# Setup of an attention and expert kernel: when the mask is converted and spread, and how many warming matmuls run

### What does this kernel compute?

```python
q = (query @ Wq.T).reshape(batch, seq, N_HEADS, HEAD_DIM)
k = (key @ Wk.T).reshape(batch, seq, N_HEADS, HEAD_DIM)
weights = jnp.einsum('bqhd,bkhd->bhqk', q, k) * scale
reweight = jnp.where(positional_mask, jnp.float32(0.0), neg_inf)
weights = weights + reweight[:, None, None, :]
causal = jnp.triu(jnp.full((seq, seq), neg_inf), k=1)
weights = jax.nn.softmax(weights + causal, axis=-1)
out = jnp.einsum('bhqk,bkhd->bqhd', weights, v).reshape(batch, seq, -1)
x = x + out @ Wo.T + bo        # then layer norm and the experts:
route = top 2 of sigmoid(x @ gate_w.T), normalised, times 2.5
routed = sum over experts of route * (silu(x @ w_gate) * (x @ w_up)) @ w_down
```

### What was edited?

Five edits. The conversion of the mask on VectorE moves from the start of its program to behind both halves of the centring. The first spread matmul moves on TensorE from ahead of the product of weights to between the fourth and the fifth key projection, and uses bank 4 for bank 0. VectorE's first `spread_out` moves behind the four `m_low`. TensorE waits for it later (ahead of the second group's projections), and ScalarE waits for the conversion before it writes over the mask's bytes. Twelve warming matmuls run for eight.

```diff
-    WARM_UP = 8
+    WARM_UP = 12
...
-        spread_mask = [bank[0], bank[0], bank[1], bank[2]]
+        spread_mask = [bank[4], bank[0], bank[1], bank[2]]
...
@@ TensorE
-            pe.wait_ge(consts_made, 2)
-            pe.wait_ge(mask_neg_made, 1)
-            spread_mask_rows(0)
             for half in range(2):
                 pe.wait_ge(wk_in[half], 16)
                 pe.wait_ge(wq_made, half + 1)
                 two_banks(bank[4:8], 2 * half, wk_s, wq_c, m_done)
             pe.wait_ge(ct_lo_made, 1)
-            pe.wait_ge(mask_made, 1)
             for j in range(8):
                 if j % 4 == 0:
                     pe.wait_ge(m_lo_made, j // 2 + 2)
+                if j == 4:
+                    pe.wait_ge(consts_made, 2)
+                    pe.wait_ge(mask_neg_made, 1)
+                    spread_mask_rows(0)
                 at_least(pe, keys_copied, j - 3)
                 project_keys(0, j, bank[j % 4])
...
             pe.wait_ge(ct_lo_made, 2)
+            pe.wait_ge(mask_made, 1)
             for j in range(4):
                 project_keys(1, j, first_key_bank[j])
@@ ScalarE
             misc = bank[6]
+            act.wait_ge(mask_neg_made, 1)
             for j in range(8):
                 keys_out(0, 0, j, bank[j % 4])
@@ VectorE
-            dve.wait_ge(mask_in, 16)
-            nc.vector.tensor_scalar(mask_neg, mask_u8, -1.0, -MASKED, ALU.add, ALU.mult
-                                    ).then_inc(mask_neg_made, 1)
...
             centre_wq(0)
+            centre_wq(1)
+            dve.wait_ge(mask_in, 16)
+            nc.vector.tensor_scalar(mask_neg, mask_u8, -1.0, -MASKED, ALU.add, ALU.mult
+                                    ).then_inc(mask_neg_made, 1)
+            for c in range(4):
+                m_low(c)
             dve.wait_ge(consts_made, 4)
             spread_out(0)
-            centre_wq(1)
-            for c in range(4):
-                m_low(c)
             dve.wait_ge(x_first_in, 16)
             statistics(0, (0, 1))
```

### Where does the old version spend its time?

How to read it: one execution, slowest core, us unless ns; L and a number is a source line. 1 busy time by engine, 2 the same in 40 slices (tenths; PEclk the granted TensorE clock), 3 DMA queues, 4 the chain that set the end, 5 groups by cost and what they waited for, 6 DMA issues and landing times.

```text
span 562.0 us, 11119 instructions
## 1 busy us (share of the span) xinstructions
PE 529.4 (94%) x3388; PEld 420.3 (75%) x3388; DVE 454.1 (81%) x1062; ACT 327.0 (58%) x599; POOL 319.0 (57%) x314
## 2 busy tenths in 40 slices
PE   7989999999999999999999984898999999999996
PEld 4767787887887887877878854786878777787774
DVE  5699887887888878878878888669797797977865
ACT  2657666666656756756666654534645546455463
POOL 2646657647647656656666644635645556455551
PEclk9999999999999999999999998799999999999999
DMA  8041011011001101101100300000000000000001
GB/s 256 18 149 38 2 38 39 6 33 37 17 20 37 32 5 37 37 0 37 37 0 28 119 1 1 1 1 1 0 20 0 19 19 0 19 0 19 19 0 39
DMA packets 10502, 16.62 MB, mean 30 GB/s; under 512 B 1714, under 2 KB 5874, under 8 KB 10354
## 3 DMA queue, kind: packets, MB, share of 16 engines
q1 hardware_dynamic: 9840, 15.05, 8.5%
q10 hardware_dynamic: 642, 1.32, 0.7%
HBM read 14.27 MB, written 2.10 MB: 29 GB/s over the span
## 4 chain that ended last, share of the span: by engine, by line
PE 70%; DVE 17%; issue 6%; ACT 3%; POOL 2%; DVEq 1%; DMA 1%; ACTq 0%; POOLq 0%
PE bank L438 14%; PE bank L440 14%; PE bank L439 14%; PE bank L479 9%; PE bank L499 8%; PE bank L488 5%; DVE keys L1216 4%; PE bank L691 2%; DVE picked L1193 1%; DVE r_lo L938 1%; PE bank L529 1%; PE bank L537 1%; DVE craw L1228 1%; DVE marked L1188 1%; PE bank L459 1%
## 5 line engine op out<-in xcount | busy, mean ns | idle before, releaser
L412 POOL TENSOR_TENSOR r_lo<-keys,r_hi 128x512 fp32r<-128x512 f32 (+1 forms) x69 | 89.4, 1300 | 85.4 <-ACT r_hi L767 85.4
L938 DVE TENSOR_TENSOR r_lo<-bank,r_hi 128x512 fp32r<-128x512 f32 x128 | 79.4, 682 | 35.3 <-ACT r_hi L767 35.3
L767 ACT ACTIVATE r_hi<-bank 128x512 fp32r<-128x512 f32 (+1 forms) x136 | 70.8, 602 | 63.0 <-PE bank L499 53.3
L342 POOL TENSOR_TENSOR probs<-probs,inv 128x512 f32<-128x512 f32 x62 | 64.5, 1061 | 74.8 <-DVE inv L1035 74.8
L334 POOL TENSOR_TENSOR probs<-probs,row_max 128x512 f32<-128x512 f32 x62 | 64.8, 1045 | 49.2 <-DVE row_max L1019 49.2
L438 PE MATMUL bank<-ct_hi,m_hi 128*128 128x256 f32 x256 | 76.3, 298 | 0.7 <-POOL ct_lo L315 0.7
L767 ACT ACTIVATE keys<-bank 128x512 f32<-128x512 f32 x128 | 72.7, 591 | 6.8 <-PE bank L440 4.8
L438 PE MATMUL bank<-r_hi,b_hi 128*128 128x256 f32 x256 | 73.8, 288 | 0.0
L439 PE MATMUL bank<-r_hi,b_lo 128*128 128x256 f32 x256 | 73.3, 286 | 0.0
L440 PE MATMUL bank<-r_lo,b_hi 128*128 128x256 f32 x256 | 73.1, 286 | 0.0
L440 PE MATMUL bank<-ct_lo,m_hi 128*128 128x256 f32 x256 | 72.5, 283 | 0.0
(11 more groups left out here) (139 smaller groups left out, 1284.7 us busy)
## 6 DMA issues: line engine op xcount, KB each, us to landing
craw<-in_ctx SPq DMA_DIRECT2D x32, 128.0 KB, 2.8
ctr<-in_ctx_t SPq DMA_DIRECT2D x16, 128.0 KB, 2.3
xt<-in_x_t SPq DMA_DIRECT2D x16, 128.0 KB, 2.4
out_x<-craw SPq DMA_DIRECT2D x8, 256.0 KB, 2.0
xall<-in_x SPq DMA_DIRECT2D x1, 1536.0 KB, 7.1
keys<-in_w_gate SPq DMA_DIRECT2D x1, 576.0 KB, 3.4
keys<-in_wk ACTq DMA_DIRECT2D x2, 256.0 KB, 4.7
keys<-in_wq SPq DMA_DIRECT2D x2, 256.0 KB, 4.1
```

The costliest lines, as they stand in the source:

```text
L342: nc.gpsimd.tensor_tensor(part, part, inv[:, 8 * half:8 * half + 8].unsqueeze(2).to_broadcast([P, 8, SEQ]), ALU.mult).then_inc(probs_made, 1)
L412: nc.gpsimd.tensor_tensor(hid_lo[0:rows, at], hid[0:rows, at], hid_hi[0:rows, at], ALU.subtract).then_inc(hid_lo_made, 1)
L767: copy = lambda dst, src: nc.scalar.activation(dst, src, ACT.Copy)
L938: sub = lambda dst, a, b: nc.vector.tensor_tensor(dst, a, b, ALU.subtract)
```

### How fast was the old version?

| what | value |
|---|---|
| device time, median of three | 565.33 us |
| the profiled execution's own time | 563.87 us |
| its span | 562.0 us |
| TensorE matmul busy | 529.4 us (94%) |
| VectorE busy | 454.1 us (81%) |
| ScalarE busy | 327.0 us (58%) |
| GpSimd busy | 319.0 us (57%) |
| the mask's first spread matmul | starts at 5.87, 0.58 us |
| the first split of m (ScalarE) | starts at 9.78 |
| copies of the first eight projections (ScalarE) | start at 13.52, 5.65 us in all |
| first scores | start at 19.22 |
| VectorE idle before the first mask addition | 4.04 us, up to 20.35 |

### What happened to the run time?

New time over old: 0.9954, so close to no change.

The changed kernel takes 562.67 us (median of nine, 561.44 to 563.68), the kernel before 565.4 us (median of nine, 563.32 to 566.7). The ratio is 0.9954, 95% interval 0.9939 to 0.9968: faster by 2.7 us, 0.46%. The profiled execution of the changed kernel took 562.57 us with a span of 560.7 us, against 563.87 us and 562.0 us before. So the two traces differ by 1.3 us, half of what the medians differ by. That gap is the first thing to explain.

The account below looks back on a forecast made before the run. The prediction took TensorE to bound the whole kernel, with the change acting on a chain in the first 25 us. Its terms, 0.8 + 0.6 - 0.3 = 1.1 us, gave 564.3 us, range 563.3 to 565.7.

Parts of the forecast that it names:

- the start of the centring: On VectorE, mask work takes 4.51 to 5.65 before centring; the change lets centring start 0.75 us earlier.
- the sum of 1.1 us: On the path to the first scores: 0.8 + 0.6 - 0.3 = 1.1 us gained.
- The conversion fits the hole and costs nothing, or a few tenths: On VectorE: centring ends near 8.4, the 1.22 us conversion near 9.6, ahead of the first split, which before began at 10.41.
- the forecast 11.0: On TensorE: the first key projections start near 11.0 instead of 11.83, limited by the split.
- the warming holds the product until 7.1 to 7.2: On TensorE: twelve warming matmuls at 0.43 us end near 7.1; product starts at 7.1 to 7.2 instead of 7.70.
- The full rate gives 0.6 us in the projections: On TensorE: full speed comes some us earlier; the first seven projection matmuls save 0.09 us each, 0.6 us.
- the mask's own matmul takes 0.3: On TensorE: the mask's matmul now stands between key projections and costs 0.3 us.
- All later work inherits the gain once: The change acts in the first 25 us; what that chain gains, all later work inherits once.
- The strongest way named to a slower end: Full speed no earlier; conversion and mask matmul delay split and projections beyond the earlier start's gain: near 566.2 us.

### Why was the prediction wrong?

The forecast was 564.3 us (563.3 to 565.7), a gain of 1.1 us. The measured time is 562.67 us, a gain of 2.7 us on the first chip and 1.96 us on another. Direction and place were right; the size was not.

**The main cause of the gain: the mask's late DMA and its conversion no longer stand ahead of the centring.** Before, VectorE could centre the query weights only after the mask had landed and been converted. In a second profile of the unchanged kernel the mask landed at 5.33 us and centring started at 6.47; in two profiles of the changed kernel it starts at 4.73 and 4.74, when the weights land. That is 1.73 us: 1.14 us of conversion and 0.59 us of waiting for 4 KB. From the second profile of either kernel (they are of two chips) the first projection starts 1.97 us earlier (12.86 to 10.89) and the first scores 1.79 us (19.85 to 18.06); the spans differ by 1.9 us. What shows the cause is the kernel before with nothing but the mask's DMA issued ahead of the key weights: centring starts at 4.84, with the old order of work and eight warming matmuls, and the kernel took 562.41 us, ratio 0.9968 (0.9953 to 0.9983), against 0.9971 (0.9958 to 0.9984) for the whole change on the same chip. With the changed order and only the wait for the landing put back ahead of the centring, 0.87 us of the 1.96 us between the medians were lost. The early centring is not enough by itself: with the mask's work moved and eight warming matmuls for twelve it started at 4.85, but the matmul rate fell to half behind it, and the kernel kept 0.24 us by the medians, 0.13% by the ratio.

**The step that failed: the start of the centring.** The prediction said that VectorE spends 4.51 to 5.65 us on the mask and that centring would start 0.75 us earlier. It took the mask's landing at 4.51 from one trace as the kernel's landing. Four profiles of kernels that wait for it in its old place in the queue have it at 4.51, 5.21, 5.33 and 5.52 us, so the trace at hand was the early one. The times said so: the profiled execution took 563.87 us, the three others 565.31 to 566.7 us. For that trace the sum of 1.1 us was good: 563.87 less 1.1 is 562.8 us, and the profiled execution of the changed kernel took 562.57 us. It was taken off the median of 565.33 us instead. With the landing of the second profile, 1.73 us for 0.75 us raises the sum from 1.1 to 2.1 us, and the measured gains are 1.96 and 2.7 us. Why the landing scatters by 1 us the traces do not show. The Trainium skill, DMA: Bandwidth & Descriptors, section Queues, rings and completion order, says that a DMA's semaphore increment lands only after every earlier write of the same DMA engine, across its queues. By that rule a small transfer behind a large one signals late. The traces fit it: behind the 256 KB of key weights the mask took 3.23 to 4.24 us from issue to landing in four profiles, ahead of them 2.87 us; but in the first of the four the mask signalled at 4.51, ahead of those key weights at 4.9. They do not tell that rule from plain queueing behind the bytes.

**The conversion fits the hole and costs nothing, or a few tenths: right in one profile, wrong in another.** The prediction put it at 8.4 to 9.6, ahead of the first split of m. It ran from 8.28 to 9.41 in the first profile of the changed kernel. There the product's first half was done at 8.72, and VectorE's split starts 0.63 us after ScalarE begins its copy in the profiles where nothing else holds it, so at 9.35: the conversion cost less than 0.1 us. In the second profile the twelve warming matmuls were over 1.1 us sooner, the product's first half was done at 7.66, and the conversion held the split from 8.34 to 9.47: 1.1 us, all that the earlier product had given. In both, VectorE's own work from the landing of the query weights to the split (4.73 to 10.65 in the first) sets the start of the projections, 10.79 and 10.89, close to the forecast 11.0; a faster product cannot move it. That the warming holds the product until 7.1 to 7.2 held in the first profile (7.19) and not in the second (6.50); the projections started within 0.1 us of each other all the same.

**The full rate gives 0.6 us in the projections, the mask's own matmul takes 0.3: right for the trace at hand, not for a later start.** From the first projection to the first scores the changed kernel takes 7.17 to 7.18 us, the kernel before 7.38 us in one profile and 6.99 us in the other. The kernel before with the mask's DMA first, which has the full rate from the second projection matmul on and no mask matmul in this stretch, takes 6.74 us. So the mask's matmul costs 0.4 us, and the rate gives 0.6 us against the one profile and 0.25 us against the other, where the projections start 1 us later and the full rate comes at the same moment (about 13.5). Together that is +0.2 or -0.2 us, not +0.3. The four warming matmuls are worth something only beside the mask's move. Alone they gave 1.0005 (0.9995 to 1.0014): the first half of the product was done early, the second waited for VectorE, and the rate then fell to half from about 11.4 to 14.8. The move without them gave 0.9987 (0.9976 to 0.9999): there the full rate came at the product, was lost at 9.1 us and came back at 15.9 us, so that the first scores started at 20.36. In these profiles the four warming matmuls keep away a loss that the move alone brings.

**All later work inherits the gain once: right.** In seven of eight profiles the span less the start of the first scores is 542.6 to 543.1 us (542.78 and 542.85 for the kernel before, 542.73 and 542.74 for the changed one). The eighth, the move alone, has 541.3 us.

**The range and the chances.** The range of 563.3 to 565.7 us went by sums of one trace and allowed nothing for where that trace lay among the executions. Faster by over 0.3% had a chance of 0.12 only, and it came. The strongest way named to a slower end, that the full rate comes no earlier while conversion and mask matmul delay the split, was partly seen: with eight warming matmuls the rate did fail, and even so the kernel was not slower.

**What stays open.** On the first chip the kernel before takes 565.4 us, on the others 564.5 and 564.62 us, while the changed kernel takes 562.67 and 562.66 us. The landing of the mask would do that if it is later on the first chip, but the one trace from there has it early. And what decides whether the full rate survives holes near 1 us was not settled; each kernel has one or two profiles, and how often the rate is lost in its other executions is not known.

### What carries over to other kernels?

Compare the profiled execution's own time with the median before you build a sum on its trace; where it is faster by more than the effect you forecast, look for the first DMA landing on its chain and ask what a later landing costs. Try a few KB that an early engine waits for ahead of the large loads in the queue: that one swap gave as much here as moving conversion, spread and waits and adding four warming matmuls. Work moved into a hole is free only as long as the hole stays; here the conversion cost less than 0.1 us while the product beside it was slow to start, and 1.1 us when it started earlier.

### What did the runs show of the hardware that was not expected?

- The full matmul rate can come and go again within the first 16 us: with eight warming matmuls and the early product it was full from 6.6 to about 9.1 us, half until 15.9 us (granted clock 0.51), then full. TensorE had been idle for 1.06 us ahead of the product's first half and 0.93 us ahead of its second. The changed kernel had holes of 0.90 and 1.16 us and kept the full rate, and so did the changed kernel that waits for the mask, with holes of 0.47 and 1.70 us. So the length of the holes alone does not sort them.
- The moment of the first step to the full rate differs between executions of one kernel: the twelve warming matmuls of the changed kernel took 5.30 us in one profile, all at the half rate, and 4.21 us in another, about five of them at the full rate (0.21 us saved by each). The Trainium skill, TensorE: Matmul & The Clock Gate, section Part 1: The HAM clock gate (the "warmup" mystery), says that the chip's activity window runs freely and "doesn't reset when your kernel starts", so that the count of slow matmuls varies from run to run. These two profiles agree.
- The granted clock reads 1.00 in the first microseconds, when the matmuls plainly go at the half rate; the later loss of the rate it does show, as 0.51. At the start the distance between matmuls is the thing to read.
- A 4 KB load issued at 1.25 us landed at 4.51, 5.21, 5.33 and 5.52 us in four profiles. The 256 KB of query weights issued at 0.81 on the other queue landed at 4.73 to 4.85 in the profiles that show it.
